# A new order of fills, sines and side work in the Fourier slots of a two-block audio tower

## The diff under test

Nothing is added to the work or taken from it; instructions are put in another order in three queues.

- TensorE: nB is filled directly behind dA and ahead of dC, nA directly behind dC. `attend` moves from two places inside the even slot (both halves) to behind the nC fill, one half in each slot. The first side place comes behind nA.
- ScalarE: `near_reciprocal` moves ahead of the nB sine. `make_bowl` part 0 moves ahead of the nB sine of the odd slot, `make_line` between that slot's nA and nC sines, `make_bowl` part 1 behind its nC sine; line and part 1 thereby run one slot earlier than before. Both squares move behind the nC sine of the even slot, back to back, one slot earlier.
- GpSimd: `score` of the head before moves between the den fold and the num fold.
- A few side pieces (transposes of "o" and "ffn") move one place ahead to fit.

```diff
@@ gpsimd, quotient(i)
                 fold(den8, den[j], 2 * L).then_inc(den8_done, 1)
+                if i:
+                    score(i - 1)
                 pool.wait_ge(taken["nC"], 2 * i + 2)
                 wait(pool, num_f_done, i)
                 fold(num8, num[j], 2 * L).then_inc(num8_done, 1)
                 side(2 * i + 2)
 
-                if i:
-                    score(i - 1)
                 pool.wait_ge(scale_done, i + 1)
@@ gpsimd, behind the heads
-                if t == 3:
+                if t == 2:
                     score(NHEAD - 1)
@@ scalar, side
-                    if at == (7, 4):
+                    if at == (7, 3):
                         keep_turned("o", behind)
...
-                    if at == (13, 4):
+                    if at == (13, 3):
                         keep_turned("ffn", behind)
@@ scalar, slot(u)
                 if u % 2 == 1 and 0 <= u - 7 < 2 * NHEAD:
                     copy_av((u - 7) // 2)
-                if u % 2 == 0 and 0 <= u - 4 < 2 * NHEAD:
-                    make_line((u - 4) // 2)
-                    make_bowl((u - 4) // 2, 1)
-                side(u, 1)
+                if u % 2 == 1 and 0 <= u - 3 < 2 * NHEAD:
+                    make_bowl((u - 3) // 2, 0)
+                if u % 2 == 0 and 0 <= u - 2 < 2 * NHEAD:
+                    near_reciprocal((u - 2) // 2)
                 if this:
                     sines(u, "nB")
-                if u % 2 == 0 and 0 <= u - 2 < 2 * NHEAD:
-                    near_reciprocal((u - 2) // 2)
-                if u % 2 == 1 and 0 <= u - 5 < 2 * NHEAD:
-                    first_square((u - 5) // 2)
-                if u % 2 == 1 and 0 <= u - 3 < 2 * NHEAD:
-                    make_bowl((u - 3) // 2, 0)
+                side(u, 1)
                 side(u, 2)
                 if nxt:
                     sines(u + 1, "nA")
+                if u % 2 == 1 and 0 <= u - 3 < 2 * NHEAD:
+                    make_line((u - 3) // 2)
                 side(u, 3)
                 if this:
                     sines(u, "nC")
-                if u % 2 == 1 and 0 <= u - 5 < 2 * NHEAD:
-                    second_square((u - 5) // 2)
+                if u % 2 == 1 and 0 <= u - 3 < 2 * NHEAD:
+                    make_bowl((u - 3) // 2, 1)
+                if u % 2 == 0 and 0 <= u - 4 < 2 * NHEAD:
+                    first_square((u - 4) // 2)
+                    second_square((u - 4) // 2)
                 side(u, 4)
@@ tensor, side
-                    if at == (7, 2):
+                    if at == (7, 1):
                         turn_batch("o", behind)
...
-                    if at == (13, 2):
+                    if at == (13, 1):
                         turn_batch("ffn", behind)
@@ tensor, slot(u)
                 this, nxt = 0 <= u < NUNIT, 0 <= u + 1 < NUNIT
-                serves = u % 2 == 0 and 0 <= u - 6 < 2 * NHEAD
                 if this:
                     fill(u, "dB", taken["nB"], u)
                 if nxt:
...
                     fill(u + 1, "d0", taken["nA"], u + 1)
                     fill(u + 1, "n0", taken["nC"], u)
                     fill(u + 1, "dA", act_done["d0"], u + 2)
-                if serves:
-                    attend((u - 6) // 2, 0)
+                if this:
+                    fill(u, "nB", taken["dB"], u + 1)
+                    fill(u, "dC", *((act_done["n0"], u + 2) if nxt else (taken["nC"], u)))
+                if nxt:
+                    fill(u + 1, "nA", taken["dA"], u + 2)
                 side(u, 1)
                 if this:
-                    fill(u, "dC", *((act_done["n0"], u + 2) if nxt else (taken["nC"], u)))
-                    fill(u, "nB", taken["dB"], u + 1)
-                if nxt:
-                    fill(u + 1, "nA", taken["dA"], u + 2)
-                if serves:
-                    attend((u - 6) // 2, 1)
+                    fill(u, "nC", taken["dC"], u + 1)
+                if 0 <= u - 5 < 2 * NHEAD:
+                    attend((u - 5) // 2, (u - 5) % 2)
                 side(u, 2)
-                if this:
-                    fill(u, "nC", taken["dC"], u + 1)
```

## What the kernel has to compute

```python
h = _L0_tok_ref(x, ...)                       # convolution over tokens, 9 taps, 64 -> 128 channels
h = h + _L0_attn_ref(_layernorm(h), ...)      # Fourier attention, 8 heads of 16
h = h + _L0_ffn_ref(_layernorm(h), ...)       # one of 16 experts, picked for each batch
h = h + _L1_attn_ref(_layernorm(h), ...)      # softmax attention, 8 heads of 64
h = h + _L1_ffn_ref(_layernorm(h), ...)       # two of 8 experts, picked for each token

# inside _L0_attn_ref
diff = q[:, :, :, None, :] - k[:, :, None, :, :]
near0 = jnp.abs(diff) < 1e-08
safe = jnp.where(near0, jnp.float32(1.0), diff)
s = jnp.where(near0, R, jnp.sin(R * safe) / safe)
score = jnp.prod(s, axis=-1)
a4 = score ** 4
attn = a4 / (jnp.sum(a4, axis=-1, keepdims=True) + EPS)
out = jnp.einsum('bhqk,bhkd->bhqd', attn, v)
```

## Baseline

| what | value |
|---|---|
| time, median of 3 runs | 1489.06 us (1488.77 to 1489.09) |
| the profiled execution: own time, span | 1487.53 us, 1485.8 us |
| PE, DVE, ACT, POOL busy | 1053.7, 1114.0, 1122.6, 1097.8 us (71%, 75%, 76%, 74%) |
| DVE multiplies (L974 and L981, 384 each) | 460.7 + 460.8 us |
| granted TensorE clock in every slice | 0.9 or more |

### One profiled run, no edit

How to read it: one execution, slowest core, us unless ns; L and a number is a source line. 1 busy time by engine, 2 the same in 40 slices (tenths; PEclk the granted TensorE clock), 3 DMA queues, 4 the chain that set the end, 5 groups by cost and what they waited for, 6 DMA issues and landing times.

```text
span 1485.8 us, 17375 instructions
## 1 busy us (share of the span) xinstructions
PE 1053.7 (71%) x4820; PEld 513.1 (35%) x4820; DVE 1114.0 (75%) x1432; ACT 1122.6 (76%) x1691; POOL 1097.8 (74%) x864
## 2 busy tenths in 40 slices
PE   4566766666676667666766676656776699999998
PEld 3112322222232223222322232212222466666666
DVE  0788889888978897888878887988888566664343
ACT  2688889888888888888888888888878666554332
POOL 3389798988888898889888988898878956442000
PEclk9999999999999999999999999999999999999999
DMA  2300000000000000000000000000000000000000
GB/s 69 99 9 27 10 6 19 18 8 6 24 13 9 7 25 12 8 6 21 12 8 8 23 12 7 10 22 9 6 6 1 2 2 3 2 1 2 8 8 15
DMA packets 29078, 20.80 MB, mean 14 GB/s; under 512 B 6572, under 2 KB 25622, under 8 KB 28982
## 3 DMA queue, kind: packets, MB, share of 16 engines
q1 hardware_dynamic: 28406, 19.43, 4.6%
q10 hardware_dynamic: 576, 0.26, 0.1%
HBM read 12.33 MB, written 7.34 MB: 13 GB/s over the span
## 4 chain that ended last, share of the span: by engine, by line
PE 37%; ACT 27%; issue 20%; DVE 14%; POOL 2%; SPq 1%; DMA 0%; DVEq 0%; ACTq 0%; POOLq 0%
DVE num L974 11%; PE pair L1348 11%; ACT pair L663 11%; PE pair L1510 4%; PE pair L1498 4%; ACT num L657 3%; ACT eight L669 3%; ACT score L692 3%; PE pair L1190 3%; PE pair L1360 2%; PE pair L1445 2%; PE pair L1320 2%; PE pair L1404 2%; PE pair L1418 2%; DVE den L981 2%
## 5 line engine op out<-in xcount | busy, mean ns | idle before, releaser
L1348 PE MATMUL pair<-q_op,k_op 10*128 10x512 bf16 x2048 | 517.1, 603 | 396.4 <-DVE num L974 313.8
L974 DVE SCALAR_TENSOR_TENSOR num<-pair,num 128x1024 f32<-128x1024 f32 x384 | 460.7, 1219 | 123.9 <-ACT pair L663 121.5
L981 DVE SCALAR_TENSOR_TENSOR den<-pair,den 128x1024 f32<-128x1024 f32 x384 | 460.8, 1217 | 56.3 <-PE pair L1348 53.8
L663 ACT ACTIVATE pair<-pair 128x1024 f32<-128x1024 f32 x384 | 380.7, 1003 | 66.2 <-PE pair L1348 64.9
L1348 PEld LDWEIGHTS pair<-q_op,k_op 10*128 10x128 bf16 x2048 | 95.5, 100 | 744.5 <-DVE num L974 388.6
L424 POOL TENSOR_TENSOR eight<-num 128x1024 f32<-128x1024 f32 x64 | 151.1, 2361 | 88.4 <-DVE num L974 88.1
L650 ACT ACTIVATE den<-pair 128x1024 f32<-128x1024 f32 x128 | 130.9, 1022 | 73.3 <-PE pair L1348 71.9
L424 POOL TENSOR_TENSOR head<-eight 128x512 f32<-128x512 f32 x128 | 162.5, 1270 | 10.0
L451 POOL TENSOR_TENSOR eight<-eight 128x1024 f32<-128x1024 f32 x64 | 150.5, 2352 | 20.1 <-ACT eight L669 19.3
L424 POOL TENSOR_TENSOR eight<-den 128x1024 f32<-128x1024 f32 x64 | 150.6, 2354 | 16.3 <-DVE den L981 16.2
L657 ACT ACTIVATE num<-pair 128x1024 f32<-128x1024 f32 x128 | 131.2, 1025 | 28.2 <-PE pair L1348 23.1
(11 more groups left out here) (207 smaller groups left out, 1493.5 us busy)
## 6 DMA issues: line engine op xcount, KB each, us to landing
k_op<-k_pieces SPq DMA_DIRECT2D x256, 12.0 KB
q_op<-q_pieces SPq DMA_DIRECT2D x256, 12.0 KB
q_pieces<-piece SPq DMA_DIRECT2D x48, 64.0 KB, 1.5
k_pieces<-piece SPq DMA_DIRECT2D x48, 64.0 KB, 1.6
xs<-in_x SPq DMA_DIRECT2D x16, 64.0 KB, 2.7
w_sb<-in_w SPq DMA_DIRECT2D x1, 1024.0 KB
out<-h SPq DMA_DIRECT2D x4, 256.0 KB, 2.3
q_op<-in_q_rows SPq DMA_DIRECT2D x16, 40.0 KB
```

The lines of the kernel that those rows point to most:

```text
L663: nc.scalar.activation(a[:, :], a[:, :], ACT.Sin).then_inc(act_done[c], 1)
L974: nc.vector.scalar_tensor_tensor(n, pair[PAIR[c]][:, :], scale, n, ALU.mult, ALU.mult).then_inc(taken[c], 1)
L981: nc.vector.scalar_tensor_tensor(d, pair[PAIR[c]][:, :], 1.0, d, ALU.mult, ALU.mult).then_inc(taken[c], 1)
L1348: mm = nc.tensor.matmul(a[:, t * 512:(t + 1) * 512], k_op[j][r:r + ROWS, lane, par * P:(par + 1) * P], q_op[j][r:r + ROWS, :, lane, :], st ...
```

## Forecast, written ahead of the run

No engine full: the latency of fill, sine, multiply and refill was taken to bound the 8.86 us slot. Half of VectorE's 1.37 us waiting, less a little, 0.55 us times 124 slots, gives 68 us: 1421 us, range 1385 to 1475.

## On the chip

Run time went down by 4.9%.

The kernel after takes 1415.66 us (median of 4 runs, 1413.46 to 1416.53) against 1489.01 us before; the ratio is 0.9505, 95% interval 0.9489 to 0.9522. That is 73.3 us less. All of it lies in the Fourier slots: from the first dB multiply to the last nC multiply the traces show 1120.4 us before and 1047.1 us after, while the stages behind take 319.0 and 321.3 us. Every engine runs as many instructions as before.

The account below looks back on a forecast made before the run.

Parts of the forecast that it names:

- What bounds the slots: Fourier slots: no engine is full; the latency of ring fill, sine, multiply and refill sets the pitch of about 8.86 us.
- The size of the gain: Fourier slots: half of VectorE's 1.37 us of waiting goes, less a little: 0.55 us a slot, 68 us over 124 slots.
- nB ahead of dC as the main gain: TensorE fills nB during ScalarE's n0, so its sine need not come 1.1 us behind n0, nor wait 0.39 us (odd slot).
- The reciprocal ahead of the nB sine as a give-back: ScalarE, even slot: the reciprocal delays the nB sine, returning some gain; with the squares, 0.3 us net loss if slower (0.08).
- The squares ahead of the next d0: ScalarE: back-to-back squares delay the d0 copy, returning some gain; with the reciprocal, 0.3 us net loss if slower (0.08).
- GpSimd as a floor near 8.1 us a slot: GpSimd, at 178.39 of 200 us, needs about 7.9 us a slot, with its hand-overs about 8.1 us.
- the ring: Fourier slots: the cycle of fill, sine, multiply and refill, whose latency was said to set the 8.86 us slot.
- score in GpSimd's wait for nC: GpSimd: score fills its wait for the last nC, 64.5 us over 46 heads or 1.4 us a head.

## Looking back

### Why the prediction was right

The forecast was 1421 us; 1415.66 us were measured.

A slot is the work of one of the 128 units, in which VectorE makes six multiplies of 128x1024; a batch takes 16 slots.

- **What bounds the slots: right.** The prediction held that no engine is full and that the latency of fill, sine, multiply and refill sets the 8.86 us of a slot. With the same instructions a slot now lasts 8.25 us, and two of the 16 slots of a batch are down to 7.36 us, where six multiplies without a wait would take about 6.8 us.
- **The size of the gain: right, but as a guess.** It was put at half of VectorE's 1.37 us of waiting, less a little: 0.55 us a slot times 124 slots. VectorE's waits fell from 1.37 to 0.82 us a slot. The half had no derivation behind it, and the parts below were sized wrong, so that the sum fits this well is partly luck.
- **nB ahead of dC as the main gain: too large a share, and in the even slots misread.** The prediction blamed `attend` and dC for the 1.1 us between the n0 copy and the nB sine of the even slot that it read; in that time ScalarE was at work on `make_line` and `make_bowl` part 1 (0.71 us each) without a gap. With nB filled ahead of dC as the only change, the kernel before took 1469.1 us: 18.7 of the 73 us, nearly all of it in odd slots. With only dC put ahead of nB again, the kernel after took 1421.5 us, 5.9 us more; the reciprocal and the first part of the bowl now stand behind n0, and ScalarE hardly waits for the nB fill (0.04 us in the mean of the odd slots, nothing in the even ones) even then.
- **The reciprocal ahead of the nB sine as a give-back: wrong.** It takes the place of the line and the bowl's second part, which are longer together. With the reciprocal and the first part of the bowl behind the nB sine again the kernel took 1420.4 us, 4.7 us more, of which 2.7 us lie in one slot of the first batch. The squares ahead of the next d0 were not tried by themselves.
- **GpSimd as a floor near 8.1 us a slot: not a floor for each slot, open as a mean.** Single slots run at 7.36 us, and the mean of 8.25 us doesn't go below 8.1. With half of `score` left out, 0.54 us of GpSimd's work a slot, the kernel took 1401.8 us, 13.8 us less, and the mean slot fell by 0.12 us only. More than half of that (1.06 of 1.88 us a batch) was VectorE's own operations on SBUF getting shorter beside GpSimd, so GpSimd's results hold up the ring in few slots.
- **score in GpSimd's wait for nC: small.** GpSimd's wait before the num fold went from 64.7 us in 800 us to nothing, but the one before the den fold grew from 3.8 to 29.8 us. With `score` put back the kernel took 1421.9 us, 6.3 us more: the move shortens one slot of a batch by 1.6 us and lengthens two others by 1.3 us together.
- **What was missed: TensorE's side work.** The prediction counted `attend` and dC ahead of nB, but not the convolutions, transposes and projections at the first two side places. They stood between the dA fill and the dC and nB fills, or between nA and nC. With the orders of ScalarE and GpSimd new, and with dC ahead of nB and `attend` at their old places, moving only this side work behind the fills took the kernel from 1458.8 to 1423.5 us: 35.3 us, the largest single step that was measured. Part of it (0.76 us a batch, or about 6 us over the 8 batches, and more) came from two transposes that stood earlier there than in the kernel before. On the kernel before the same work is worth less: TensorE's whole new order gave 29.0 us there and nB ahead of dC alone 18.7, which leaves about 10 us for the side work and `attend` together.

The main cause of the measured 73.3 us: work that the ring doesn't wait for was taken out from between the fills (TensorE) and from ahead of the sines that were due (ScalarE), so that VectorE waits 0.55 us less a slot. Neither queue does it alone: TensorE's new order by itself gave 29.0 us (1458.95) and removed the wait before dC of the even slots (0.52 to 0.01 us); ScalarE's and GpSimd's by themselves gave 29.2 us (1458.78) and removed the wait before nA (0.55 and 0.83 us in even and odd slots to 0.02 and 0.06). Beside the others' new orders TensorE's is worth 43.1 us (1458.8 to 1415.7), of which 35.3 are the place of its side work and 7.8 the order of nB and dC and the place of `attend` together. How the share of ScalarE and GpSimd splits among the bowl, line, squares, reciprocal and `score` was only tested for two pieces, the 4.7 and 6.3 us above; the place of line and squares wasn't tried by itself.

### What to carry to other kernels

Where several engines pass buffers round in program order, look in each queue for what stands between the last release and the next fill, the rare side work too: an instruction that nobody waits for at that moment belongs behind the ones that somebody waits for. Judge the parts of such a reorder both ways, alone on the old kernel and taken out of the new one: nB ahead of dC was worth 18.7 us in the one and 5.9 us in the other, since the parts cover for each other. Read the pitch by slot of the period rather than as a mean: here slots of 7.36 us lie beside slots of 9 to 10 us, and the long ones have different limits (table loads on ScalarE, VectorE's own side work, convolutions on TensorE). Look at single slots also before a cost of a few microseconds is explained: 2.2 of the 5.9 us came from one operation in one slot.

### What the runs showed of the hardware

A VectorE operation with both inputs in SBUF can wait out a whole GpSimd instruction. Two equal instructions of the kernel after (128x128, L856), first VectorE's timeline, then GpSimd's:

```profile
616.44 2.20 DVE L856 TENSOR_TENSOR nrm_o<-o_raw,o_rec 128x128 f32<-128x128 f32 x1
618.56 2.34 DVE L981 SCALAR_TENSOR_TENSOR den<-pair,den 128x1024 f32<-128x1024 f32 x2
620.83 0.27 DVE L856 TENSOR_TENSOR nrm_o<-o_raw,o_rec 128x128 f32<-128x128 f32 x1
```

```profile
616.14 2.35 POOL L424 TENSOR_TENSOR eight<-num 128x1024 f32<-128x1024 f32 x1
618.45 2.40 POOL L451 TENSOR_TENSOR eight<-eight 128x1024 f32<-128x1024 f32 x1
620.92 1.31 POOL L424 TENSOR_TENSOR head<-eight 128x512 f32<-128x512 f32 x1
```

The first began during a GpSimd fold and took 2.20 us, to 0.15 us past the fold's end; the second ran at the change from one GpSimd instruction to the next, in 0.27 us. The den multiplies, with one input in PSUM, ran beside GpSimd at 2.34 us for two. The Trainium skill, SBUF — State Buffer, section "SBUF: two separate sides", says that VectorE and GpSimd share a pair of ports as an exclusive lock, held for a whole instruction, and that VectorE needs it for two SBUF inputs against a GpSimd instruction that reads SBUF; this trace agrees. In the kernel after, the 128x512 operation of VectorE at L836, which has two SBUF inputs, took 2.45 us in the mean of seven (0.70 at the least) against 1.93 us before: a small part of the gain, 17.2 against 13.5 us over the seven, was given back there. That is not a matter of GpSimd being busier: with `score` put back behind the num fold the seven took 13.6 us again, with GpSimd busy for 747 of 800 us as in the kernel after (749). So a change of order in GpSimd's queue can lengthen VectorE's instructions, and a change in another queue can shift where they meet: with dC filled ahead of nB again, the first of the seven took 2.87 us instead of 0.70.
